# Sheaf pass of a four-layer graph network: messages in two float32r parts, 44 of 52 columns summed by source on TensorE

### What is the reference?

```python
def reflection(a, b):
    h = jax.nn.relu(jnp.concatenate([a, b], axis=1) @ W1.T + b1)
    return h @ W2.T + b2
def householder(v):
    vn = v / jnp.maximum(jnp.linalg.norm(v, axis=1, keepdims=True), 1e-12)
    return jnp.eye(d, dtype=v.dtype)[None] - 2.0 * vn[:, :, None] * vn[:, None, :]
F_s = householder(reflection(xs, xd))
F_d = householder(reflection(xd, xs))
L_sd = -jnp.einsum('eki,ekj->eij', F_s, F_d)
...
msg_s = coef[:, None] * jnp.einsum('eij,ej->ei', L_sd, xd)
msg_d = coef[:, None] * jnp.einsum('eji,ej->ei', L_sd, xs)
out = x - jnp.zeros_like(x).at[src].add(msg_s) - jnp.zeros_like(x).at[dst].add(msg_d)
return jax.nn.relu(out)
```

### Which lines change?

The message of an edge is cut into two float32r parts in place of three bf16 pieces, double buffered by chunk. TensorE sums 44 columns by source in 22 steps, with float32r operands; GpSimd scatters 8. VectorE still builds a column's one-hot in bf16, each column signalled by itself, and ScalarE copies it to a float32r one, four deep. The masked messages are made per column, one step ahead, in four small buffers, in place of six large operations into a buffer of a whole chunk. The filling scans are split over two steps, the sums by destination too, and the steps of the other work are moved.

```diff
@@ -2050,9 +2050,9 @@
                     act.activation(log[:, :], total[:, :], ACT.Ln).then_inc(logged, 1)
 
 
-SS = 36
+SS = 44
 SC = J - SS
-STEPS = 18
+STEPS = 22
 NQ13 = J // QC
 E8 = 8
 N8 = NP // E8
@@ -2103,18 +2103,19 @@
         dst_in = [s.sb(f"dst{k}", [P, J, W]) for k in range(2)]
         eighth_in, within_in = ([s.sb(f"{n}{k}", [P, SS]) for k in range(2)] for n in ("eighth", "within"))
         all_src = s.sb("allsrc", [P, SC * P], I16)
-        same = [s.sb(f"same{k}", [P, SC, P], BF16) for k in range(2)]
+        same = [s.sb(f"same{k}", [P, SC, P], F32R) for k in range(2)]
         sums = [s.sb(f"sums{k}", [P, J, FD]) for k in range(2)]
         filled = [s.sb(f"filled{k}", [P, J, W]) for k in range(2)]
         ends = [s.sb(f"ends{k}", [P, J, F2]) for k in range(2)]
         v, prod, once = s.sb("v", [P, J, F2]), s.sb("prod", [P, J, F2]), s.sb("once", [P, J, F2])
         twice = s.sb("twice", [P, J, F2])
         dots, inv2 = s.sb("dots", [P, J, 2]), s.sb("inv2", [P, J, 2])
-        pieces = [s.sb(f"piece{n}", [P, J, MW], BF16) for n in range(3)]
-        within_hot = s.sb("withinhot", [P, SS, E8], BF16)
-        masked = [s.sb(f"masked{k}", [P, 3, SS, E8, FD], BF16) for k in range(2)]
+        pieces = [s.sb(f"piece{k}", [P, 2, J, MW], F32R) for k in range(2)]
+        within_hot = s.sb("withinhot", [P, SS, E8])
+        masked = [s.sb(f"masked{r}", [P, 2, 2, E8, FD], F32R) for r in range(4)]
         eighths, none = s.sb("eighths", [P, N8], F16), s.sb("none", [P, AB], BF16)
-        eighth_hot = [s.sb(f"eighthhot{n}", [P, 2, N8], BF16) for n in range(2)]
+        eighth_hot = [s.sb(f"eighthhot{n}", [P, N8], BF16) for n in range(4)]
+        exact_hot = [s.sb(f"exacthot{n}", [P, N8], F32R) for n in range(4)]
         marks, limits = s.sb("marks", [P, 2]), s.sb("limits", [P, 2])
         spare_f, place = s.sb("spare", [P, 1]), s.sb("place", [P, SC])
         offset = [s.sb(f"offset{k}", [P, SC]) for k in range(2)]
...
@@ -2205,7 +2206,7 @@
                         pool.sem_inc(g.gate, 1)
                     pool.indirect_dma_start(g.by_src[k][r], rows(to_row[k][:, n:n + 1]), to_add[k][:, n, 0:FD], None,
                                             compute_op=ALU.add).then_inc(summed[k][r], 16)
-                    if n == SC // 2 and not (first and k == 0):
+                    if n == 1 and not (first and k == 0):
 
                         b = a.prev()
                         for r in range(NSUM):
@@ -2219,8 +2220,8 @@
                     for j in range(J):
                         if gathers is not None:
                             gather(gathers, j)
-                        if scatters is not None and j % 3 == 1 and 4 <= j < 4 + 3 * SC:
-                            scatter(scatters, (j - 4) // 3, first)
+                        if scatters is not None and j % 6 == 5 and j < 6 * SC:
+                            scatter(scatters, j // 6, first)
                 pool.iota(ends[0][:, :, :].rearrange("p j f -> p (j f)").bitcast(I32)[:, 0:N8], pattern=[[1, N8]],
                           base=0, channel_multiplier=0).then_inc(numbered, 1)
                 for a in (At(0, 0), At(0, 1)):
...
@@ -2262,26 +2265,45 @@
 
                 def build_hot(a, n):
 
-                    S = a.c * STEPS + n
+                    for j in (2 * n, 2 * n + 1):
+                        if j == 0:
+                            dve.wait_ge(cuts_in[a.k], a.turn * 32 + 32)
+                        if not (early(a, 1) and j < 4):
+                            dve.wait_ge(hot_cast, a.c * SS + j - 3)
+                        dve.tensor_scalar(eighth_hot[j % 4][:, :], eighths[:, :], eighth_in[a.k][:, j:j + 1], None,
+                                          ALU.is_equal).then_inc(hot_built, 1)
+
+                def mask(a, n):
+
                     if n == 0:
-                        dve.wait_ge(cuts_in[a.k], a.turn * 32 + 32)
-                    if not (early(a, 1) and n < 2):
-                        dve.wait_ge(hot_used, S - 1)
+                        dve.wait_ge(shortened, a.c * 2 + 2)
+                    if not (early(a, 1) and n < 4):
+                        dve.wait_ge(hot_used, a.c * SS + 2 * n - 6)
+                    many = [P, 2, E8, FD]
                     for c in range(2):
                         j = 2 * n + c
-                        last = dve.tensor_scalar(eighth_hot[n % 2][:, c, :], eighths[:, :],
-                                                 eighth_in[a.k][:, j:j + 1], None, ALU.is_equal)
-                    last.then_inc(hot_built, 1)
+                        last = dve.tensor_tensor(masked[(a.k * STEPS + n) % 4][:, :, c, :, :],
+                                                 pieces[a.k][:, :, j, 0:FD].unsqueeze(2).to_broadcast(many),
+                                                 within_hot[:, j, :].unsqueeze(1).unsqueeze(3).to_broadcast(many),
+                                                 ALU.mult)
+                    last.then_inc(masked_ready, 1)
+
+                def fill(a, cs):
+                    for c in cs:
+                        last = scan_sum(dve, filled[a.k][:, :, c], keep_ps[a.k], dst_in[a.k][:, :, c],
+                                        filled[1 - a.k][:, J - 1, c:c + 1])
+                    return last
 
                 def begin(o, a):
 
+                    dve.wait_ge(edges_in[a.k], a.turn * 48 + 48)
+                    o.link(dve.tensor_copy(keep_ps[a.k], keep_in[a.k][:, :]))
+                    fill(a, range(0, 9))
+
+                def spread(o, a):
+
                     i, k = a.turn, a.k
-                    dve.wait_ge(edges_in[k], i * 48 + 48)
-                    o.link(dve.tensor_copy(keep_ps[k], keep_in[k][:, :]))
-                    for c in range(W):
-                        last = scan_sum(dve, filled[k][:, :, c], keep_ps[k], dst_in[k][:, :, c],
-                                        filled[1 - k][:, J - 1, c:c + 1])
-                    o.link(last)
+                    o.link(fill(a, range(9, W)))
                     dve.wait_ge(gathered[k], i * (16 * J) + 16 * J)
                     dve.tensor_copy(ends[k][:, :, 0:FD], rows_t[k][:, :, 0:FD])
                     dve.tensor_copy(scale_ps[k][:, :, 0], filled[k][:, :, FD])
@@ -2336,42 +2358,30 @@
                         o.link(dve.tensor_tensor(halves(twice), halves(twice), wide(scale_ps[k]), ALU.mult))
                         dve.sem_inc(cut, 1)
                     else:
-                        n = part - 6
-                        dve.wait_ge(shortened, c * 3 + n + 1)
-                        o.link(dve.tensor_tensor(twice[:, :, 0:FD], twice[:, :, 0:FD], pieces[n][:, :, 0:FD],
+                        dve.wait_ge(shortened, c * 2 + 1)
+                        o.link(dve.tensor_tensor(twice[:, :, 0:FD], twice[:, :, 0:FD], pieces[k][:, 0, :, 0:FD],
                                                  ALU.subtract))
                         dve.sem_inc(cut, 1)
 
-                def sum_by_dst(o, a):
+                def sum_by_dst(o, a, half):
                     i, k = a.turn, a.k
-                    if not a.is_first():
+                    if half == 0 and not a.is_first():
                         dve.wait_ge(stored[k], i * 16)
-                    for c in range(FD):
+                    for c in range(half * FD // 2, (half + 1) * FD // 2):
                         last = scan_sum(dve, sums[k][:, :, c], keep_ps[k], twice[:, :, FD + c],
                                         sums[1 - k][:, J - 1, c:c + 1])
-                    o.link(last)
-                    dve.sem_inc(summed_dst, 1)
+                    if half == 1:
+                        o.link(last)
+                        dve.sem_inc(summed_dst, 1)
 
                 def find_within(o, a):
                     dve.wait_ge(cuts_in[a.k], a.turn * 32 + 32)
+                    if not early(a, 1):
+                        dve.wait_ge(masked_ready, a.c * STEPS)
                     many = [P, SS, E8]
                     o.link(dve.tensor_tensor(within_hot[:, :, :],
                                              g.count_f[:, 0:E8].unsqueeze(1).to_broadcast(many),
                                              within_in[a.k][:, :].unsqueeze(2).to_broadcast(many), ALU.is_equal))
-
-                def mask(o, a, n):
-
-                    part, js = n // 2, slice(n % 2 * (SS // 2), (n % 2 + 1) * (SS // 2))
-                    if n == 0 and not early(a, 2):
-                        dve.wait_ge(hot_used, (a.c - 1) * STEPS)
-                    dve.wait_ge(shortened, a.c * 3 + part + 1)
-                    many = [P, SS // 2, E8, FD]
-                    last = dve.tensor_tensor(masked[a.k][:, part, js, :, :],
-                                             pieces[part][:, js, 0:FD].unsqueeze(2).to_broadcast(many),
-                                             within_hot[:, js, :].unsqueeze(3).to_broadcast(many), ALU.mult)
-                    if n == 5:
-                        o.link(last)
```

(112 more changed lines are left out.)

### What did one profiled run look like?

How to read it: one execution, slowest core, us unless ns; L and a number is a source line. 1 busy time by engine, 2 the same in 40 slices (tenths; PEclk the granted TensorE clock), 3 DMA queues, 4 the chain that set the end, 5 groups by cost and what they waited for, 6 DMA issues and landing times. The chain is left out here.

```text
span 26217.6 us, 410168 instructions
## 1 busy us (share of the span) xinstructions
PE 21492.3 (82%) x146729; PEld 17945.6 (68%) x146729; DVE 19442.3 (74%) x37909; ACT 5858.9 (22%) x8048; POOL 15876.6 (61%) x15101
## 2 busy tenths in 40 slices
PE   0688858999957999969999469999999996688886
PEld 0677757888856888858888446666666664477775
DVE  4799987888866777757777456666666665799997
ACT  0455532333310000000000011111111110344443
POOL 1555556666645555545666578888888885344444
PEclk9999978999978999979999779999999998799998
DMA  5222221222211111111111111111111112422221
GB/s 89 62 76 73 73 58 33 44 44 44 42 30 37 33 33 35 34 29 32 32 32 32 19 20 20 20 20 20 20 20 20 20 20 24 154 65 65 65 65 44
DMA packets 1399521, 1114.63 MB, mean 43 GB/s; under 512 B 981162, under 2 KB 1249413, under 8 KB 1371621
## 3 DMA queue, kind: packets, MB, share of 16 engines
q0 software_dynamic: 597024, 173.16, 9.1%
q1 hardware_dynamic: 673220, 555.48, 7.7%
q10 hardware_dynamic: 127872, 366.23, 3.8%
HBM read 642.31 MB, written 450.97 MB: 42 GB/s over the span
## 5 line engine op out<-in xcount | busy, mean ns | idle before, releaser
L973 PE MATMUL gat_e_found<-gat_e_parts,gat_e_lowhot 128*128 128x442 f32 (+1 forms) x27776 | 5649.1, 365 | 716.3 <-DVE gat_e_rows L937 597.2
L973 PEld LDWEIGHTS gat_e_found<-gat_e_parts,gat_e_lowhot 128*128 128x128 f32 x27776 | 5252.4, 193 | 1112.5 <-DVE gat_e_rows L937 749.7
L760 POOL DMA_INDIRECT rgcn_e_rows<-rel_t,rgcn_e_index x3968 | 3753.0, 946 | 2817.8 <-DMA rgcn_e_rows<-rel_t,rgcn_e_index 1514.2
L1928 PEld LDWEIGHTS rgcn_e_found<-rgcn_e_parts,rgcn_e_lowhot 128*128 128x128 bf16 x52080 | 5028.9, 99 | 589.9 <-issue 526.6
L1928 PE MATMUL rgcn_e_found<-rgcn_e_parts,rgcn_e_lowhot 128*128 128x224 bf16 x52080 | 5238.0, 263 | 119.4 <-issue 112.5
L1091 POOL DMA_INDIRECT gat_e_rows<-att_t,gat_e_index x3968 | 3772.8, 951 | 2513.3 <-DMA gat_e_rows<-att_t,gat_e_index 1403.1
L2447 PE MATMUL sheaf_e_bysrc<-sheaf_e_eighthhot,sheaf_e_masked 128*128 128x392 bf16 x26784 | 4812.4, 338 | 587.1 <-DVE sheaf_e_eighthhot L2272 586.8
L2447 PEld LDWEIGHTS sheaf_e_bysrc<-sheaf_e_eighthhot,sheaf_e_masked 128*128 128x128 bf16 x26784 | 2667.7, 102 | 2466.3 <-DVE sheaf_e_eighthhot L2272 658.6
L2194 POOL DMA_INDIRECT sheaf_e_rows<-sheaf_t,sheaf_e_index x3224 | 3693.6, 1146 | 985.8 <-issue 982.2
L2931 POOL DMA_INDIRECT typed_e_rows<-typed_t,typed_e_index x1736 | 1657.6, 955 | 1691.4 <-DMA typed_e_rows<-typed_t,typed_e_index 733.4
L973 PE MATMUL typed_e_found<-typed_e_parts,typed_e_lowhot 128*128 128x400 f32 x11904 | 2453.3, 360 | 45.0 <-DVEq L2821 45.0
(11 more groups left out here) (509 smaller groups left out, 24944.6 us busy)
## 6 DMA issues: line engine op xcount, KB each, us to landing
typed_e_types<-in_type_t SPq DMA_DIRECT2D x62, 1536.0 KB
sumsatt<-gat_e_sums ACTq DMA_DIRECT2D x62, 1404.0 KB
rgcn_e_low<-low_d SPq DMA_DIRECT2D x124, 640.0 KB
typed_t<-typed_p_y SPq DMA_DIRECT2D x98, 765.0 KB
sumsatt<-gat_e_sums ACTq DMA_DIRECT2D x62, 1092.0 KB
gat_e_rows<-att_t,gat_e_index POOLq DMA_INDIRECT x3968
rgcn_e_rows<-rel_t,rgcn_e_index POOLq DMA_INDIRECT x3968
sumsrel<-rgcn_e_sums ACTq DMA_DIRECT2D x124, 416.0 KB
```

The source lines that it names most:

```text
L760: pool.indirect_dma_start(self.rows[k][:, j, :], None, table, rows(self.index[k][:, j:j + 1]))\
L973: last = pe.matmul(self.found_ps[n % 2][:, c + b, 0:w], hot[:, k, col * P:(col + 1) * P], self.table.column(part, k)[:, b * w:(b + 1) * w] ...
L1928: last = pe.matmul(found_ps[at % 2][:, c, 0:NHI * FD], low_hot[at % 2][:, n, c * P:(c + 1) * P], short.column(part, n), start=n == 0 and p ...
```

### What were the times without the change?

| | before |
|---|---|
| median of 3 runs | 26221.0 us (26214.65 to 26243.74) |
| profiled execution | 26219.28 us, its span 26217.6 us |
| TensorE matmul busy | 21492.3 us, 82% |
| TensorE weight load busy | 17945.6 us, 68% |
| VectorE busy | 19442.3 us, 74% |
| ScalarE busy | 5858.9 us, 22% |
| GpSimd busy | 15876.6 us, 61% |
| sheaf pass in the span | about 15140 to 22180 us |

### What was predicted before the run?

No engine was taken as full, so order decides: VectorE's early steps (about 42 us) and TensorE's later ones (about 70), with one step of lead, give 109 us, about 111 with clock dips. Saving about 90 us: 26130 us, range 25830 to 26420.

### What happened to the run time?

Run time went down by 2.5%.

| | before | after |
|---|---|---|
| median of 8 runs | 26223.25 us | 25568.38 us (25554.15 to 25591.31) |
| ratio | | 0.9749, 95% interval 0.9738 to 0.9759 |
| profiled span | 26217.6 us | 25581.7 us |
| sheaf pass, first to last matmul of the source sum | 6771 us | 6233 us |
| one turn of it | 110.05 us | 101.44 us |

The kernel is 2.5% faster. The profiled spans differ by 636 us: the source sum of the sheaf pass gives 538, the typed pass 132, and the rest shifts by some 35 the other way. A turn is taken here from VectorE's one copy of the keep flags in each of the 62 turns, (last start - first start) / 61.

The account below looks back on a forecast made before the run.

Parts of the forecast that it names:

- the price of the new turn: Sheaf pass, one turn after the change: 109 us at full clock, about 111 us with the clock's dips.
- VectorE's early steps: Steps 0 to 6 of a sheaf-pass turn: VectorE sets about 42 us there and TensorE idles.
- TensorE's later ones: Steps 7 to 21 of a sheaf-pass turn: set by TensorE, about 70 us.
- dips of the clock: Sheaf-pass turn: the clock's dips bring it from 109 us at full clock to about 111 us.
- The turn before: Sheaf pass before the change: 62 turns of about 112.4 us each.
- the hidden layer's part of a step: TensorE in the sheaf pass: the hidden layer's matmuls stay at some 2.3 us a step in 13 steps.
- the structure: Sheaf-pass turn: no engine is full, so order decides; VectorE sets steps 0 to 6, TensorE steps 7 to 21.
- The masks: VectorE in the sheaf pass: 15.4 us a turn in bulk become 44 small operations of 0.36 to 0.42 us, about 17 us.
- the casts: ScalarE in the sheaf pass: 44 added casts of 1.5 us, 66 us a turn, bringing it to about 82 us.
- The price of the float32r matmuls: TensorE's source sum: 3.16 us for 16 matmuls of 400 columns, 22 steps 69.6 us a turn in place of 74.7.
- The forecast saving of 1.4 us: Sheaf pass: each turn 1.4 us shorter than before, so that 62 turns give back about 90 us.
- The feared other side: Sheaf pass: lower TensorE clock in full steps, or casts joining the chain; turn 115 us, kernel 26380 us; chance of slower 0.37.

### Why was the prediction wrong?

The forecast was 26130 us, 90 us less than before, for a turn (one chunk of the sheaf pass; there are 62) that was to go from 112.4 to 111 us. The kernel took 25568 us, and the turn went from 110.05 to 101.44.

**The main cause of the outcome.** TensorE's own list became shorter in the part of the turn that it sets, and GpSimd stopped holding the turn up. 352 float32r matmuls at 0.185 us, 65.1 us, took the place of 432 bf16 ones at 0.166 us, 71.7 us, and the full step of two columns (source sum and hidden layer) takes 4.76 us where it took 5.79. By the turn TensorE is busy 93.0 us where it was 100.4. GpSimd's share, 3.8 us of the turn's 8.6, is shown by itself: with its scatters cut from 16 to 8 in the kernel before, and nothing else changed, the turn took 106.27 us and the kernel 0.9913 of its time, some 230 us. In that kernel TensorE was busy 99.0 us a turn and idle 7.3; after the whole change it is busy 93.0 and idle 8.5. So the remaining 4.8 us a turn, about 300 us, are 6.0 us less busy time of TensorE and 1.2 us more idle time. The other parts of the change were not put in one by one. That TensorE's work counts in the changed kernel is shown by two runs: four columns given back to GpSimd, 32 matmuls or about 6 us, took 5.0 off the turn, and bf16 operands, 0.29 us a full step, took 3.0. The last 132 us came from the typed pass, which the change does not touch.

**The step that failed: the price of the new turn, 111 us for 101.4.** It was added up from VectorE's early steps (42 us less 3 for the lead), TensorE's later ones (70) and dips of the clock (2). Each term was too long; they measured 35.2, 66.4 and nothing. That is 9.6 us a turn, some 590 us of kernel time. The turn before was put 2.4 us too long, which took back 146 us, and the 132 us of the typed pass were not in the forecast at all.

**Mis-sized: the hidden layer's part of a step.** The forecast took 2.3 us, the sum of busy times of rows that overlap. The starts of two neighbouring steps give 1.65 us, and they stood in the trace of before. So full steps came to 5.3 us instead of 4.76. Steps 7 to 21 were put at 70 us; the forecast's own terms, 5.3 us for the 12 of these steps that hold a part of the hidden layer and 3.0 for the other 3, give 72.6, and 66.4 were measured.

**Mis-sized: the early steps.** They were put at 42 us less 3 for the lead, and took 35.2: VectorE needed 39.9 for its part, and TensorE, with one-hots and masks ready ahead, entered step 7 before VectorE had finished step 6. Another 2 us were added for dips of the clock that did not cost anything: the slow matmuls (4.7 us a step for 3.1) lie in steps where TensorE waits anyway, and the granted clock of the stretch was 0.97, 0.96 before.

**Wrong: the turn before.** 112.4 us was the stretch of the pass divided by 62, with its start and end in it. From start to start of the same instruction it is 110.05 us. The forecast saving of 1.4 us was a small difference of two large numbers, each of them wrong by more than the difference.

**Right.** The masks (0.36 to 0.42 us; 0.376) and the casts (1.5 us; 1.50), and the structure: VectorE sets steps 0 to 6 of the 22 steps of a turn and still the next one, TensorE the later ones. Leaving 3.2 us out of VectorE's early steps took 3.0 off the turn. The price of the float32r matmuls was nearly right: 69.6 us a turn were forecast and the rows add up to 69.6 (4314.8 us in 62 turns), but 22 rows of 3.11 us are 68.4, and the rest is work at the lower clock. That the figures agree to the digit is luck.

**Left out of the account: GpSimd.** The forecast saw it busy all the time and said that it would stop being a limit, but set no time against it. This is no error of its sum, in which the turn before was read from the trace and the turn after is set by others; it is a cause that the forecast did not name. GpSimd held the others through a chain of three. In the turn looked at, the buffer that it let go late kept ScalarE's copy waiting 20 us, VectorE waited 3.4 us for the copy, and TensorE idled 5.4 us for VectorE's one-hots. With 8 scatters fewer VectorE did not wait for the copy.

**The feared other side.** The forecast gave 26380 us for a turn of 115 us, if TensorE's longer idle time in the early steps lowered its clock in the full ones or if the casts of the one-hots joined the chain. The lower clock stayed in the early steps. The casts are a link of the chain there, but the one step of lead keeps TensorE from waiting for them in the full steps. Without the lead the kernel took 27614 us and the turn 131.15. The Trainium skill gives a ScalarE copy in SBUF 224 cycles and one for each element at ScalarE's 1.2 GHz (VectorE: DVE Perf Modes, The TRN2 errata), by which an estimate for 1568 elements is 1.49 us; the trace agrees with 1.50.

**Not foreseen: the typed pass**, 3362 to 3230 us with unchanged code. Its loop fetched 147 packets of instructions before and 8 after. The eight kernels measured here fall into the same two groups, 3317 us or more with 147 or 148 packets and 3233 us or less with 7 or 8. Moving the later code by 64 VectorE and 32 TensorE instructions changed nothing, so what sets it is open. That the fetches cause the time is not shown; the two only go together.

### What carries over to other kernels?

Take the length of a step from the starts of the same instruction in neighbouring steps, never from the sum of its matmul rows. An engine that is busy all the time but does not seem to release anyone should be followed through the buffers that it lets go, since a buffer freed late comes back as another engine's wait. Where a conversion is put between the producer and TensorE, build the operands one step ahead: here the same work without the lead took 29.7 us more a turn.

### What did the runs show of the hardware?

- Matmuls of 392 columns, each with a weight load of its own, start 0.166 us apart in bf16 and 0.179 in float32r (medians; 0.185 us for the mean of a step of 16). The float32r weight load takes 188 ns (median), the bf16 one 98. The length of the load does not set the spacing: it is longer than the 0.179 us, and the float32r lookups of another pass stand 0.182 us apart at 400 columns and 0.201 us at 442, with loads of the same 188 ns. What makes float32r 13 ns slower than bf16 is not shown.
- Behind waits of 1.35 to 5.4 us within a stream TensorE's granted clock fell to its lower level, 1.2 GHz, for a part of the next step in some cases: 16 matmuls took 4.7 us in place of 3.1. Where most steps had such a wait, as without the lead, the granted clock was 0.91 and the same work kept TensorE busy 102.7 us a turn for 93.0.
- The same unchanged loop took 3228 to 3453 us with how other parts of the program were written, 3317 us or more where it fetched 147 or 148 instruction packets and 3233 or less with 7 or 8. What causes it is open.
